# The attention phase's batch loop: fourteen written-out steps against a two-step hardware loop

## What was changed

`iterate` in `attention_phase` writes out steps -1, 0 and 1, runs steps 2 to 13 as six turns of a loop whose body holds an even and an odd step, and writes out steps 14, 15 and 16. All five engines' programs go through it. Inside the loop b is `2 * i` or `2 * i + 1` with i in a register: the values of the waits and the DRAM addresses of the transfers are computed from it, while the buffers in SBUF and PSUM stay constants, as they depend on the parity alone. The instructions that compute, their operands and their order are the same.

```diff
             step(-1, 1, False, True, False)
             step(0, 0, True, True, False)
-            for b in range(1, B - 1):
-                step(b, b % 2, True, True, True)
+            step(1, 1, True, True, True)
+            with eng.Fori(1, B // 2 - 1) as i:
+                step(2 * i, 0, True, True, True)
+                step(2 * i + 1, 1, True, True, True)
+            step(B - 2, 0, True, True, True)
             step(B - 1, 1, True, False, True)
             step(B, 0, False, False, True)
```

## The program it belongs to

```python
h = einsum('bhid,oi,od->bho', x, weighted_sum, weight)       # 16 x 512 x 256
h = concatenate([h, txt], axis=1)                            # 16 x 640 x 256
h = h + attn(layernorm(h), Wq, bq, Wk, bk, Wv, bv, Wo, bo)   # causal, 16 heads of 16
h = h + ffn(layernorm(h), sim_matrix, gates, q_proj, k_proj, v_proj, o_proj)  # 16 experts

# attn:
scores = einsum('bhqd,bhkd->bhqk', Q, K) / sqrt(16)
weights = softmax(where(causal, scores, -inf), axis=-1)
return einsum('bhqk,bhkd->bhqd', weights, V) ... @ Wo.T + bo
```

## Where the time went without the edit

| | |
|---|---|
| median of 3 runs | 3704.62 us (3700.17 to 3707.09) |
| profiled execution | 3700.17 us, span 3698.4 us |
| instructions | 62492 |
| PE busy | 3490.2 us (94%) |
| PEld (weight load) busy | 2923.6 us (79%) |
| DVE busy | 2866.7 us (78%) |
| ACT busy | 984.0 us (27%) |
| POOL busy | 735.2 us (20%) |
| queue of instruction fetches (q8) | 180 packets, 2.95 MB, 0.3% of 16 engines |

### Its profile

How to read it: one execution, slowest core, us unless ns; L and a number is a source line. 1 busy time by engine, 2 the same in 40 slices (tenths; PEclk the granted TensorE clock), 3 DMA queues, 4 the chain that set the end, 5 groups by cost and what they waited for, 6 DMA issues and landing times.

```text
span 3698.4 us, 62492 instructions
## 1 busy us (share of the span) xinstructions
PE 3490.2 (94%) x24532; PEld 2923.6 (79%) x24532; DVE 2866.7 (78%) x6381; ACT 984.0 (27%) x1462; POOL 735.2 (20%) x923
## 2 busy tenths in 40 slices
PE   6888857999999999699999999999999999999998
PEld 6888833555555555399999999999999999999997
DVE  6767667888888888277887787787787778877866
ACT  2444414565655565411101101100110110011011
POOL 2444442323232323210000000000010000000002
PEclk9999968999999999789999999999999999999999
DMA  5555453444444342120000000000000000000000
GB/s 193 179 202 195 153 153 78 98 105 98 104 97 109 90 109 72 41 96 1 22 8 22 15 22 8 15 22 8 22 15 22 8 15 22 8 15 22 1 15 22
DMA packets 99485, 231.68 MB, mean 63 GB/s; under 512 B 13392, under 2 KB 53968, under 8 KB 99216
## 3 DMA queue, kind: packets, MB, share of 16 engines
q1 hardware_dynamic: 99216, 228.00, 21.3%
HBM read 153.59 MB, written 74.38 MB: 62 GB/s over the span
## 4 chain that ended last, share of the span: by engine, by line
PE 54%; DVE 3%; issue 1%; ACT 0%; POOL 0%; DMA 0%; POOLq 0%; DVEq 0%
PE c_q_ps L1528 12%; PE c_q_ps L1530 12%; PE c_q_ps L1529 11%; PE c_y_ps L1586 4%; PE c_y_ps L1587 4%; PE c_y_ps L1588 3%; PE c_y_ps L1563 2%; PE c_y_ps L1558 1%; DVE c_h_res L1502 1%; PE c_x_ps L1548 1%; PE c_x_ps L1549 1%; PE c_x_ps L1550 1%; PE c_x_ps L1608 1%; PE c_x_ps L1607 1%; PE c_x_ps L1597 1%
## 5 line engine op out<-in xcount | busy, mean ns | idle before, releaser
L1528 PE MATMUL c_q_ps<-c_p_hi,c_xt_hi 128*128 128x384 f32 x2560 | 887.0, 346 | 9.2 <-DVE c_qkv L1346 4.5
L1530 PE MATMUL c_q_ps<-c_p_hi,c_xt_lo 128*128 128x384 f32 x2560 | 867.7, 339 | 0.0
L1529 PE MATMUL c_q_ps<-c_p_lo,c_xt_hi 128*128 128x384 f32 x2560 | 864.8, 338 | 0.0
L710 DVE TENSOR_REDUCE b_neg_max<-b_mx_ps 128x1 f32<-128x512 f32 (+3 forms) x1536 | 684.5, 483 | 100.7 <-PE b_mx_ps L811 76.0
L677 ACT ACTIVATE b_ex<-b_st_ps 128x1024 f32<-128x1024 f32 (+1 forms) x512 | 496.8, 971 | 426.7 <-PE b_st_ps L831 417.8
L1528 PEld LDWEIGHTS c_q_ps<-c_p_hi,c_xt_hi 128*128 128x128 f32 x2560 | 484.1, 189 | 44.0 <-issue 10.6
L1529 PEld LDWEIGHTS c_q_ps<-c_p_lo,c_xt_hi 128*128 128x128 f32 x2560 | 484.4, 189 | 25.2
L808 PE MATMUL b_mx_ps<-b_ks,b_qs 96*128 96x512 bf16 (+3 forms) x1536 | 423.7, 314 | 68.0 <-DVE b_consts_bf L703 29.8
L1530 PEld LDWEIGHTS c_q_ps<-c_p_hi,c_xt_lo 128*128 128x128 f32 x2560 | 483.8, 189 | 0.0
L1349 DVE SCALAR_TENSOR_TENSOR c_qkv<-c_q_ps,c_w,c_qkv 128x384 f32<-128x384 f32 x600 | 368.6, 616 | 101.1 <-PE c_q_ps L1530 97.4
L1349 DVE SCALAR_TENSOR_TENSOR c_qkv_odd<-c_q_ps,c_w,c_qkv_odd 128x384 f32<-128x384 f32 x525 | 323.6, 616 | 92.5 <-PE c_q_ps L1530 78.3
(11 more groups left out here) (212 smaller groups left out, 5620.7 us busy)
## 6 DMA issues: line engine op xcount, KB each, us to landing
a_x_in<-x_t SPq DMA_DIRECT2D x16, 2048.0 KB, 9.3
s_pieces<-a_pieces SPq DMA_DIRECT2D x16, 1920.0 KB, 7.5
b_qs<-s_pieces SPq DMA_DIRECT2D x64, 240.0 KB
b_ks<-s_pieces SPq DMA_DIRECT2D x64, 240.0 KB
s_h<-a_h SPq DMA_DIRECT2D x16, 640.0 KB, 10.2
s_v<-a_v_out SPq DMA_DIRECT2D x16, 640.0 KB, 3.4
b_qs<-s_pieces SPq DMA_DIRECT2D x64, 160.0 KB
b_ks<-s_pieces SPq DMA_DIRECT2D x64, 160.0 KB
```

The lines of the kernel that those rows point to most:

```text
L710: last = nc.vector.tensor_reduce(neg_max[:, g % 2, j, to:to + 1], mx_bank[:, unit % 2, col:col + k1 - k0], AX.X, ALU.max, negate=True)
L1528: nc.tensor.matmul(dst, xt_hi[:, s, c, rows], p_hi[:, c, e], start=(c == 0), stop=False)
L1529: nc.tensor.matmul(dst, xt_hi[:, s, c, rows], p_lo[:, c, e], start=False, stop=False)
L1530: last = nc.tensor.matmul(dst, xt_lo[:, s, c, rows], p_hi[:, c, e], start=False, stop=(c == NC - 1))
```

## A guess before measuring

The prediction took the attention phase to be bound by TensorE and VectorE together, with no work removed. It added about 11 us for late handoffs to 3704.6 us, giving about 3716 us, range 3696 to 3780 us.

## Measured

New time over old: 1.0086, so slower.

| | before | after |
|---|---|---|
| median | 3704.09 us (3700.17 to 3707.09, 4 runs) | 3736.22 us (3734.12 to 3737.72, 4 runs) |
| span of the profiled execution | 3698.4 us | 3736.2 us |
| instructions executed | 62492 | 66193 |

The ratio is 1.0086, with a 95% interval of 1.0074 to 1.0098: 32 us slower. The compute instructions are the same in number on every engine; what is new are 3701 instructions for registers and branches.

What follows compares the result with a forecast made beforehand.

Steps and rivals of the forecast that it cites:

- bound by TensorE and VectorE together: Attention phase: each engine waits for the other in turn, 80.2 us in 235 waits and 62.7 us in 138, over 780 us.
- The register arithmetic: Ahead of semaphore waits in the looped attention steps: 351 late handoffs each grow by about 0.03 us, about 11 us.
- The branch: At the end of each of six attention loop turns: named as added by the change, with no time given.
- The time: Whole kernel: 3704.6 + 11 = about 3716 us, range 3696 to 3780 us; slower was given 0.50.
- upper end: Of the range, 3780 us: every TensorE wait delays the stream, not only the late ones, at several times the cost.
- The strongest way to the other side: Attention loop: arithmetic runs wholly ahead of the engines, as in the front phase, nothing moves, 3704 us; no separate chance given.
- Fewer instructions to fetch: Part of the strongest way to the other side: could make the kernel a few microseconds less than 3704 us.

## Looking back

### Why the time rose by 32 us, and why the prediction had the sign and not the cause

**The main cause is the jump back.** The loop body of two attention steps is too long for what TensorE holds of its program, so each of the five jumps back leaves it idle until its instructions have been fetched: the branch takes 4.7 to 5.6 us (25.1 us for the five), against 0.21 to 0.24 us in the shorter loop of the front phase. Packets of instructions for TensorE arrive within the stall, and none arrive while the front phase's loop jumps. The looped stretch of the attention phase grew by 30.2 us. TensorE's five idle times ahead of its first matmul after a jump make 22.4 us of that; the other 7.8 us fall where the engines take up their handoffs again and TensorE's granted clock is lower (0.62 over 6.84 us after the first stall), and how much of them is the clock was not separated in this kernel. With VectorE alone looped, one of five nearly equal stalls left the clock at 1.00 and cost 1.8 us, the four others, with a granted clock of 0.50 behind them, 4.8 to 5.5 us each. With TensorE alone looped the kernel took 3739.1 us against 3707.1 us, all of the loss. With the same front-phase loop stretched from 778 to 2330 instructions on TensorE, the jump there rose from 0.21 to 3.67 us: it is the length, not the phase. With four steps in a turn, so that two jumps are taken instead of five, the loss was 15 us.

**That the phase is bound by TensorE and VectorE together** held. A stall on either reached the end time: TensorE alone looped cost 32 us, VectorE alone 22 us, and both at once 32 us, since they stall side by side.

**The register arithmetic, priced at 11 us,** was the step that failed. The prediction let each of 351 late handoffs grow by 0.03 us, while it had itself read, from a pair of instructions with the same spacing in a looped and in a written-out batch, that such a wait hides. The 0.03 us was the gap within that pair, and the written-out batch, without any register wait, has a gap of 0.04 us: it measured nothing of what a register costs. The handoffs did not grow (75.1 us in 229 waits after, 80.2 us in 235 before), and with four steps in a turn TensorE executed the same 1230 register operations at half the loss. The term is zero within what these runs can tell.

**The branch** was named ("a branch at the end of each of six loop turns") and given no price. This was the missing term: 30 us. The front phase was the only loop that the prediction looked at; its turn on TensorE has 778 instructions, the attention phase's 2752, and VectorE's 93 against 474. The size of the body was in reach before the run, as the profile counts the instructions. Page "Runtime: NRT & Kernel Launch" of the Trainium skill (Instruction fetch mechanics) puts what TensorE holds at 2048 instructions and the other engines' at 512. The trace agrees on TensorE, with 1554 free and 2330 not. On VectorE a turn of 474 stalled, and on ScalarE 193 were free and 383 stalled, so for these two the measurement decides: a turn has to stay well below the page's total. The page's other statement, that a jump out of the two blocks held must wait for a fetch, is not borne out on TensorE: the turn of 1554 instructions came in six packets, and the jump back over them waited for none.

**The time** of 3716 us was 20 us short of the measured 3736.2; the direction held, and the range of 3696 to 3780 us contained it, but that was luck: its upper end had been set wide for waits that turned out to cost nothing.

**The strongest way to the other side,** arithmetic that hides wholly and a time of 3704 us, was half true: it hides, and the jumps cost the 32 us all the same. Fewer instructions to fetch was wrong outright: the packets that carry TensorE's instructions rose from 180 to 195, since each turn is fetched again.

What stays open: why one stall takes 4.7 us and the next 5.6; whether the bulk transfers lengthen them; and how the 7.8 us beyond TensorE's idle time divide between the clock and the handoffs. None of it was tried.

### What to carry to other kernels

Before rolling a loop, count the instructions of one turn on each engine, weight loads and matmuls both, and compare them with a loop of the same kernel whose jump is known to be free: a short loop says nothing about a long one. If the turn is too long, the price is the number of jumps taken times the stall of the slowest engine on the path, plus the clock's fall behind it, so fewer turns are cheaper (two jumps instead of five: 15 us instead of 32) and an engine on the path is best left written out. But a longer turn can push further engines over what they hold: with four steps in a turn ScalarE and SyncE stalled too, which they had not with two, loads were issued later, and 4.4 us were lost in steps without any jump of TensorE. Register arithmetic ahead of waits is the smaller worry: 1074 more register operations on TensorE, 34 us at 0.032 us each, ran beside its work and cost nothing that these runs can tell.

### What the runs showed of the hardware

- A jump back over 2330 to 2752 instructions on TensorE took 3.7 to 5.8 us, and over 5501 instructions, with four steps in a turn, no longer: 3.7 and 4.6 us. Over 778 or 1554 it took 0.21 to 0.24 us.
- While TensorE's loops of 778 and 1554 instructions ran on in the front phase, no packet of its instructions was moved (150 to 440 us, and 200 to 437 us). In the first long branch two were, of 16384 bytes each. VectorE's loop added packets of 8192 bytes on another queue.
- VectorE stalled by 2.4 to 2.6 us in each of its jumps over 474 instructions when it alone was looped, and by up to 4.2 us when TensorE and others jumped at the same moment.
- ScalarE jumped for nothing over 193 instructions and stalled by up to 6.8 us over 383. SyncE's next instruction came 0.25 to 0.27 us after a jump over 190 instructions, and 4.4 to 4.7 us after one over 376.
- After 4.2 us without work TensorE's granted clock was 0.62 over the next 6.84 us: 37 matmuls were started there instead of 86. With VectorE alone looped it was 0.50 over 6.83 us behind 2.6 us without work (29 matmuls started), and stayed at 1.00 behind 2.5 us another time (43 in 7.00 us).
- Plain register operations took 0.032 us each on TensorE and 0.040 us on VectorE, and 1074 more of them on TensorE left the steps 2, 3, 4, 7, 8 and 10, which hold no jump, at their old length with four steps in a turn.
